# The last eleven of 24 weight batches: where the weight and its difference are added

### What is the reference?

```python
def ternary_quant(w_fp32, g=64):
    w = w_fp32.astype(bfloat16)
    w_g = w.reshape(-1, g)
    scale = clip(mean(abs(w_g), axis=-1, keepdims=True), 1e-08, None)
    q = clip(round(w_g / scale), -1, 1)
    w_hat = (q * scale).reshape(w.shape)
    return w + stop_gradient(w_hat - w)          # rounded to bf16 at each step

gu = einsum('bsd,hd->bsh', x, ternary_quant(w_gate_up))   # (4096, 512)
gate, up = split(gu, 2, axis=-1)
h = silu(gate) * up
y = einsum('bsh,dh->bsd', rms_norm(h), ternary_quant(w_proj))   # (512, 2048)
```

### What does the change do?

The constant `SUMMED` says from which batch on VectorE adds. It becomes 24, the number of batches. Then `total` is called for no batch, and for batches 13 to 23 `transpose_weights` waits for `q_diff` in place of `q_total`, and makes 16 matmuls of 128x128 per batch in place of 8.

```diff
-        SUMMED = 13
+        SUMMED = NBATCH
```

### What did one profiled run look like?

The page is one execution under the profiler, slowest core; times in us unless marked ns, Lnnn a source line. Parts: engine busy times, 40 slices in busy tenths (PEclk is TensorE's granted clock), DMA queues, the critical chain, the costliest instruction groups (busy, mean ns, idle before and its releaser), DMA issues. The chain is left out here.

```text
span 1222.7 us, 14943 instructions
## 1 busy us (share of the span) xinstructions
PE 1110.2 (91%) x5231; PEld 660.3 (54%) x5288; DVE 823.0 (67%) x1243; ACT 444.8 (36%) x754; POOL 517.8 (42%) x468
## 2 busy tenths in 40 slices
PE   6669758678999999999999999999999999899997
PEld 6558523234864477445844477446844585454443
DVE  6999999995786348853787358744785278535423
ACT  5323434454134422443244423342344313333432
POOL 2565566555443425441542335342534253215322
PEclk9789888879999999999999999999999999899998
DMA  7201021220210011000210020000200020100000
GB/s 253 100 0 53 18 69 53 86 61 1 69 35 1 1 50 55 1 1 1 71 35 1 1 69 35 1 1 2 82 20 1 1 70 1 34 1 1 35 1 35
DMA packets 28026, 42.92 MB, mean 35 GB/s; under 512 B 1329, under 2 KB 9521, under 8 KB 27953
## 3 DMA queue, kind: packets, MB, share of 16 engines
q1 hardware_dynamic: 27952, 41.95, 10.5%
HBM read 33.55 MB, written 8.39 MB: 34 GB/s over the span
## 5 line engine op out<-in xcount | busy, mean ns | idle before, releaser
L486 PE MATMUL bank<-x3t,wgu_t 128*128 128x512 f16 x1792 | 416.3, 387 | 30.2 <-DVE ht L1167 17.1
L486 PEld LDWEIGHTS bank<-x3t,wgu_t 128*128 128x128 bf16 x1792 | 175.1, 99 | 252.2 <-DVE ht L1167 21.6
L929 POOL TENSOR_TENSOR acc<-acc,ht 128x512 f32<-128x512 f32 x120 | 152.7, 1273 | 349.0 <-ACT ht L784 348.9
L493 PE MATMUL bank<-wproj_t,hid 128*128 128x512 bf16 x967 | 235.5, 384 | 11.4 <-DVE tr L1093 7.1
L458 PE MATMUL bank<-xnt,wqkv_hi 128*128 128x512 f32 x768 | 197.5, 401 | 7.9 <-DVE tr L1093 6.8
L1167 DVE TENSOR_TENSOR ht<-ht,bank 128x512 f32<-128x512 f32 x128 | 86.5, 676 | 173.4 <-PE bank L486 136.1
L493 PEld LDWEIGHTS bank<-wproj_t,hid 128*128 128x128 f16 x1024 | 101.1, 99 | 130.3 <-DVE tr L1093 7.6
L458 PEld LDWEIGHTS bank<-xnt,wqkv_hi 128*128 128x128 f32 x768 | 146.9, 193 | 38.8 <-issue 7.0
L778 ACT ACTIVATE hid<-ht 128x512 f16<-128x512 f32 x128 | 80.6, 629 | 209.3 <-DVE ht L1167 209.3
L1172 DVE TENSOR_TENSOR hid<-ht,hid 128x512 f16<-128x512 f32 x128 | 103.0, 805 | 72.1 <-ACT hid L778 72.0
L784 ACT ACTIVATE ht<-ht,grow 128x512 f32<-128x512 f32 x120 | 86.6, 722 | 126.6 <-DVE hid L1172 126.6
(11 more groups left out here) (166 smaller groups left out, 1268.6 us busy)
## 6 DMA issues: line engine op xcount, KB each, us to landing
raw_q<-in_L_ffn_w_gate_up_dram SPq DMA_DIRECT2D x32, 256.0 KB, 2.8
xn<-in_L_attn_x_dram SPq DMA_DIRECT2D x7, 1024.0 KB, 5.1
x<-in_L_attn_x_dram SPq DMA_DIRECT2D x7, 1024.0 KB, 6.5
out_dram<-xn SPq DMA_DIRECT2D x7, 1024.0 KB, 8.7
raw_q<-in_L_ffn_w_proj_dram SPq DMA_DIRECT2D x16, 256.0 KB, 2.8
raw_a<-in_L_attn_W_qkv_dram SPq DMA_DIRECT2D x4, 768.0 KB, 8.3
xn<-in_L_attn_x_dram SPq DMA_DIRECT2D x4, 256.0 KB, 3.5
raw_out<-in_L_attn_W_out_dram SPq DMA_DIRECT2D x1, 1024.0 KB, 12.5
```

The lines of the kernel that those rows point to most:

```text
L486: last = pe.matmul(bank[:], wgu_t[:, k, first_row:first_row + P], x[:, part, k], start=(n == 0), stop=(n == 2 * KD - 1))
L493: last = pe.matmul(ps[4 + t][:], hid[:, part, k % HR, t * P:(t + 1) * P], wproj_t[:, k], start=(k == 0 and part == 0), stop=(k == MT - 1 a ...
L929: pool.tensor_tensor(acc[:], acc[:], ht[:, m % 2], ALU.add).then_inc(acc_done, 1)
```

### What were the times without the change?

| what | before |
|---|---|
| median of 3 runs | 1225.24 us (1223.32 to 1225.73) |
| the profiled execution's own time | 1224.94 us |
| its span in the trace | 1222.7 us |
| TensorE matmul busy | 1110.2 us, 91% of the span |
| VectorE busy | 823.0 us, 67% |
| GpSimd busy | 517.8 us, 42% |
| ScalarE busy | 444.8 us, 36% |
| 250 to 270 us: TensorE, VectorE, GpSimd busy | 12.08, 19.52, 12.27 of 20.00 us |
| 310 to 330 us: TensorE, VectorE, GpSimd busy | 20.00, 14.18, 7.98 of 20.00 us |

### What was expected?

It took a round to be bound by a loop through GpSimd, not by busy VectorE. 2.5 + 0.6 - 1.2 = 1.9 us, or 4.7 us with the second gap, weighted about 3 us: 1222.2 us, range 1219.6 to 1224.8.

### Faster or slower?

The kernel now needs 0.6% less time.

| what | before | after |
|---|---|---|
| median | 1223.32 us (1222.42 to 1225.73, 5 runs) | 1216.14 us (1215.33 to 1218.47, 5 runs) |
| ratio | | 0.994, 95% interval 0.9929 to 0.9952 |
| span of the profiled execution | 1222.7 us | 1214.9 us |
| VectorE busy in the span | 823.0 us | 812.1 us |
| TensorE matmul busy in the span | 1110.2 us | 1113.7 us |

The kernel became 7.2 us (0.6%) faster, more than the forecast range of 1219.6 to 1224.8 us allows. The median of 1225.24 us on which the prediction stood came from three runs; five give 1223.32 us.

A forecast was written before the change was run, and what follows sets the result against it.

The forecast's parts named there:

- a loop through ScalarE's square and three GpSimd operations: Rounds from 209 to 290 us: hidden difference, ScalarE's square, three GpSimd operations (1.26, 1.89, 1.90 us), then VectorE's waiting subtraction.
- the rounding would end before GpSimd starts: Without the addition, VectorE's rounding starts about 0.6 us earlier and ends by 255.99, just ahead of GpSimd's start at 256.02.
- the gap of 0.36 us: GpSimd's wait between addition of squares and multiplication goes in seven rounds: 2.5 us.
- the second gap: GpSimd's other gap, 0.40 us, goes if the scale row slips between two GpSimd operations: 2.8 us more, somewhat under even chances.
- the round of tile 10: Round whose rows were read, taken as a loop through GpSimd like the others: 0.36 us, or 0.76 with luck.
- The double round of tile 11: Round at 272 us with two batches, where GpSimd waits straight for VectorE: the full 0.6 us won there.
- TensorE's price: 88 more matmuls fall mostly into TensorE's idle time; the last two batches lie on its path, charged 1.2 us for both.
- The last three rounds: Rounds after the double round hang on GpSimd or TensorE, so nothing was counted as won there.
- the more favourable branch: Case in which the scale row slips between two GpSimd operations and both GpSimd gaps go: 4.7 us won in all.

### Why was the prediction right in its direction and too small in its size?

**Main cause.** Eleven additions left VectorE, 7.5 us of busy time, and the kernel won 7.2 us. But these numbers agree by accident. The addition mattered by its place: it stood just ahead of two VectorE operations, the rounding and the scale row (the small scaling of the group sums, L1002), and pushed them to where GpSimd's operations hold them up, after which GpSimd's next operation waited for them. A held row takes longer than the same operation does elsewhere and ends together with a GpSimd operation: the rounding took 1.41 us in place of 0.43, the scale row 0.84 in place of 0.17. In a plain round, the work beside one hidden tile with nothing else in it, both of GpSimd's waits went, 0.36 and 0.40 us, and the round fell from 7.80 to 6.96 us. With spare reductions of the same length at the same place all was lost again (ratio to the kernel before 1.0003, 0.9993 to 1.0012). With the same reductions a few instructions earlier, mostly where VectorE waits for GpSimd anyway, two thirds to three quarters of the gain stayed (0.9961, 0.9948 to 0.9973, against 0.994 for the changed kernel).

**Right: the busy VectorE is not the limit in the plain rounds.** The prediction read the rounding's 1.41 us as 0.43 us of work and a wait for GpSimd, and the round as a loop through ScalarE's square and three GpSimd operations. That stood in tiles 6 to 9: with the spare reductions ahead of VectorE's weight difference, 0.6 us of VectorE's time each, these rounds kept the changed kernel's length to 0.01 us. And with GpSimd's addition of squares halved, 0.72 us for 1.26, and every VectorE addition kept, the kernel was about 5 us faster (0.9962, 0.9947 to 0.9976). The GPSIMD Engine Reference of the Trainium skill, Specifications, says that GpSimd shares its SBUF interfaces with VectorE and contends with VectorE instructions in a two-port mode or with two SBUF inputs. The trace agrees: the rounding took 1.41 us beside GpSimd's addition of squares and 0.43 us just ahead of it.

**Right, but by a hair: the rounding would end before GpSimd starts.** Forecast 255.99 against 256.02; in the changed kernel it ended 0.03 us ahead as well, and the gap of 0.36 us went.

**Wrong: the second gap was given less than even chances.** The sum came to 1.9 us without it and 4.7 with it, and the forecast time lay between. In fact the scale row slipped into the seam between GpSimd's two operations, the moment at which one ends and the next begins, in every round from tile 5 to tile 10 but one, and in the first half of tile 11. A plain round won 0.84 us, both gaps closed, where the prediction had 0.36 us as more likely and 0.76 with luck. The exception is tile 6 (0.32 us), where another VectorE operation, L1130, was itself held and the scale row came too late. Why the seam lets a row in was not tried; the timelines show only that it does.

**Wrong: the round whose rows were read is not a loop through GpSimd.** The prediction took the round of tile 10 for one like the others, 0.36 or 0.76 us; it won 1.77. Its loop ended in VectorE's subtraction waiting for GpSimd's third operation. In the kernel before that is so in the round ahead of it, where the subtraction L1034 is held for 2.07 us. In tile 10 a statistics pass (L1047, 2.46 us) stands between, and the subtraction starts 1.5 us after that operation's end at 261.84, and isn't held:

```profile
252.52 2.07 DVE L1034 TENSOR_TENSOR yq_set<-yq_set,wb_set 128x1024 bf16<-128x1024 bf16 x1
...
263.37 0.68 DVE L1034 TENSOR_TENSOR yq_own<-yq_own,wb_own 128x1024 bf16<-128x1024 bf16 x1
```

So VectorE runs through there, and every microsecond of its stream counts, held time too: the addition (0.60), the rounding (0.98) and the scale row (0.67), less 0.48 for the small statistics operation L1053, which is now held in their place: 1.77 us, three times the removed 0.6. VectorE runs through in tiles 5 and 11 as well, but there another small operation, L1015, goes from 0.16 to 1.48 us in place of the two and takes most of their held time back. Tile 5 won 0.85 us. The double round of tile 11 won 1.58, 0.85 for its first batch and 0.73 for its second, where the prediction had 0.96, or 1.36 with the second gap.

**Wrong: TensorE's price.** The prediction charged 1.2 us for the last two batches at the lower clock. At that clock the price was about right: in both kernels with spare reductions the 16 transposes of batch 22 took 1.65 us, where eight had taken 0.80. But in the changed kernel TensorE's clock was granted in full there. The 16 took 0.89 us, and the gate and up matmuls behind them 3.62 us in place of 4.83. The last three rounds, which the prediction put at nothing, won 0.81 us together and the tail lost 0.81: nothing in the sum. Leaving the 88 matmuls out altogether made no measurable difference (0.9947, 0.993 to 0.9963, against 0.994). What keeps the clock up there stays open.

**The sum.** Forecast, in the more favourable branch: 2.5 + 0.6 + 2.8 - 1.2 = 4.7 us. Measured by rounds: 0.85 + 0.32 + 0.84 + 0.86 + 0.84 + 1.77 + 1.58 = 7.06 us for tiles 5 to 11, and 0.81 - 0.81 for the rest. Of the 2.4 us between, 1.2 is TensorE's charge, 1.0 the round of tile 10, and the remaining rounds together make up the rest. The forecast time went by about 3 us, the two branches weighted, so the odds of the second gap cost a further 1.7 us. About 1.9 us more of the miss of the forecast time, 1222.2 against 1216.14 us, is the starting point: 1225.24 us from three runs, 1223.32 from five. Even so the 7.2 us won are more than the range's most favourable 5.6.

### What carries over to other kernels?

Where VectorE looks busy throughout, compare the same operation's duration in different rounds: a row that takes 1.41 us here and 0.43 us there is a wait in disguise, and its end shows on whom. Work that is removed just ahead of such a row is worth its own time plus the held time that goes with it in a round where VectorE runs through, less what other rows are then held in their place, and the gaps of the other engine in a round where that engine closes the loop. Which of the two a round is has to be read in that round, down to the row that closes it. When a gain equals the removed busy time, put the same work back elsewhere in the order before believing that busy time was the limit.

### What did the runs show of the hardware that was not expected?

Which VectorE rows are held beside a GpSimd tensor_tensor depends on their operands. The one-input tensor_scalar is held (bf16 output: 0.17 us becomes 0.84, 0.43 becomes 1.41; fp32 128x4, L1053: 0.17 becomes 0.65), and so are tensor_tensor operations with two SBUF inputs, bf16 (0.68 becomes 2.07), fp32 (L1130, 0.68 becomes 1.34) and even 128x2 (L1015, 0.16 becomes 1.48). The reduction L999 (1.21 us), the batch statistics (2.46 us for four) and the product with PSUM, L1167 (0.63 to 0.67 us), are not. VectorE: DVE Perf Modes of the Trainium skill, Why PSUM operands drop a tier, says that PSUM has only one VectorE read port, so that a PSUM operand keeps an operation out of the mode that needs both SBUF read ports. The product's unchanged duration, 0.67 us at 230.79 us beside GpSimd's multiplication, agrees.

A held row can get in at the seam between two GpSimd operations that follow each other without a gap. VectorE's timeline after, then GpSimd's:

```profile
211.02 0.17 DVE L1002 TENSOR_SCALAR gsc<-grs 128x16 bf16<-128x16 f32 x1
...
211.54 1.48 DVE L1015 TENSOR_TENSOR row_bound<-row_max 128x2 f32<-128x2 f32 x1
```

```profile
209.89 1.26 POOL L929 TENSOR_TENSOR acc<-acc,ht 128x512 f32<-128x512 f32 x1 [1.98 <-ACT ht L784]
211.11 1.90 POOL L869 TENSOR_TENSOR yq_xn<-yq_xn,gsc 128x1024 bf16<-128x1024 bf16 x1
```

GpSimd's last 0.13 us (211.02 to 211.15) no longer hold it; half a microsecond later the next small operation is held until 213.02, just after L869's end at 213.01. GpSimd can be the one that is lengthened too: beside VectorE's L1130, which ended at 223.21, the multiplication that started at 222.63 took 2.34 us in place of 1.90.

GpSimd's one-input tensor_scalar, the normalization in four operations, holds in the same way. First the kernel before, then the one after:

```profile
281.70 0.17 DVE L1002 TENSOR_SCALAR gsc<-grs 128x16 bf16<-128x16 f32 x1
```

```profile
280.01 3.26 POOL L885 TENSOR_SCALAR xn<-xn,vec 128x512 f32<-128x512 f32 x4 [0.22 <-POOL vec L877]
```

```profile
273.45 0.66 DVE L1002 TENSOR_SCALAR gsc<-grs 128x16 bf16<-128x16 f32 x1
```

```profile
272.56 3.02 POOL L885 TENSOR_SCALAR xn<-xn,vec 128x512 f32<-128x512 f32 x4 [0.22 <-POOL vec L877]
```

In the kernel before, the third of the four starts at 281.76, so the scale row at 281.70 met a seam and took 0.17 us. In the one after, the second runs from 273.31 to 274.08, and the scale row that starts in it is held until 274.11. So a fast row beside a busy GpSimd doesn't show that GpSimd's operation leaves it alone: the place of the seams has to be looked at first.
